# Graph attention and edge messages: three loads with a wait each, head sums moved in the order of work, edge products handed to ScalarE

**Profiler page.** The page is one execution under the profiler, slowest core; times in us unless marked ns, Lnnn a source line. Parts: engine busy times, 40 slices in busy tenths (PEclk is TensorE's granted clock), DMA queues, the critical chain, the costliest instruction groups (busy, mean ns, idle before and its releaser), DMA issues. The chain is left out here.

```text
span 8658.4 us, 94969 instructions
## 1 busy us (share of the span) xinstructions
PE 5155.8 (60%) x17809; PEld 3769.6 (44%) x17809; DVE 5043.3 (58%) x11565; ACT 1684.8 (19%) x4652; POOL 4032.7 (47%) x3802
## 2 busy tenths in 40 slices
PE   5775558244536776676666745552555546777764
PEld 4664338244424444364443544552333343344443
DVE  3332223655549999816664266663666516888854
ACT  0001110000016666613332000000000022333320
POOL 6772000255556666527774106665555434444410
PEclk8886665555559899977776655555776768888875
DMA  4442000144445555504443103334565513222210
GB/s 123 132 132 75 20 37 23 35 72 73 74 101 156 155 154 153 140 32 115 117 117 76 41 8 82 84 84 104 156 164 161 136 50 87 66 65 65 65 31 15
DMA packets 643761, 774.20 MB, mean 89 GB/s; under 512 B 363928, under 2 KB 438394, under 8 KB 643461
## 3 DMA queue, kind: packets, MB, share of 16 engines
q0 software_dynamic: 199632, 519.38, 22.3%
q1 hardware_dynamic: 413275, 253.53, 12.5%
q10 hardware_dynamic: 30816, 0.89, 0.2%
HBM read 652.63 MB, written 50.05 MB: 81 GB/s over the span
## 5 line engine op out<-in xcount | busy, mean ns | idle before, releaser
L797 POOL DMA_INDIRECT aa_rows<-source,aa_idx x516 | 699.4, 1355 | 417.1 <-DMA aa_first<-by_dst_step_first 283.4
L1489 POOL DMA_INDIRECT e_rows<-table_up,e_idx x532 | 543.6, 1022 | 606.3 <-DMA e_rbf<-in_rbf_t 474.6
L812 PE MATMUL aa_sums<-aa_rows,ident 128*128 128x258 f32 x2048 | 623.6, 443 | 298.9 <-ACT aa_rows L836 293.1
L812 PE MATMUL ac_sums<-ac_rows,ident 128*128 128x264 f32 x960 | 400.9, 588 | 547.0 <-DVE ac_rows L898 547.0
L797 POOL DMA_INDIRECT ac_rows<-table_kv,ac_idx x484 | 509.6, 1053 | 414.8 <-DMA ac_first<-by_row_step_first 270.3
L797 POOL DMA_INDIRECT ab_rows<-source,ab_idx x516 | 545.0, 1056 | 198.9 <-issue 152.0
L836 ACT ACTIVATE aa_rows<-aa_rows,aa_score 128x129 f32<-128x129 f32 x2064 | 633.0, 391 | 11.9
L812 PEld LDWEIGHTS aa_sums<-aa_rows,ident 128*128 128x128 f32 x2048 | 409.1, 215 | 513.4 <-ACT aa_rows L836 457.4
L653 POOL DMA_INDIRECT by_dst_slots<-sd_pair,sd_place_i x440 | 446.6, 1015 | 374.4 <-DMA sd_pair<-in_pairs_by_dst 179.1
L356 POOL DMA_INDIRECT e_rows<-in_x,e_idx x532 | 504.7, 949 | 162.1 <-issue 152.5
L812 PEld LDWEIGHTS ac_sums<-ac_rows,ident 128*128 128x128 f32 x960 | 266.6, 291 | 672.8 <-DVE ac_rows L898 612.1
(11 more groups left out here) (473 smaller groups left out, 11863.0 us busy)
## 6 DMA issues: line engine op xcount, KB each, us to landing
aa_here<-own SPq DMA_DIRECT2D x129, 256.0 KB, 3.1
sd_row_r<-by_dst_key_in SPq DMA_DIRECT2D x110, 256.0 KB, 4.6
sd_lo_r<-by_dst_key_in_lo SPq DMA_DIRECT2D x110, 256.0 KB, 5.1
sr_row_r<-by_row_key_in SPq DMA_DIRECT2D x104, 256.0 KB
sr_lo_r<-by_row_key_in_lo SPq DMA_DIRECT2D x104, 256.0 KB
e_attr<-in_ea SPq DMA_DIRECT2D x133, 128.0 KB
ab_here<-own SPq DMA_DIRECT2D x129, 128.0 KB
ac_here<-own SPq DMA_DIRECT2D x121, 128.0 KB, 3.4
```

The source lines that it names most:

```text
L797: pool.indirect_dma_start(out=rows[b][:, j, :], out_offset=None, in_=table, in_offset=bass.IndirectOffsetOnAxis(ap=idx[b][:, j:j + 1], axi ...
L812: nc.tensor.matmul(sums[b % 2][:, g, 0:wide], m.ident[:, :], rows[b][:, j, value + g * wide:value + (g + 1) * wide], start=(j == 0), stop= ...
L1489: pool.indirect_dma_start(out=rows[b][:, j, :], out_offset=None, in_=table, in_offset=bass.IndirectOffsetOnAxis(ap=idx[b][:, j:j + 1], axi ...
```

**Old kernel.**

| what | us |
|---|---|
| time before, median of 3 runs | 8607.15 |
| the profiled execution, its own time | 8660.39 |
| its span | 8658.4 |
| busy PE / DVE / ACT / POOL | 5155.8 / 5043.3 / 1684.8 / 4032.7 |
| aa: gathers on POOL, busy (idle before them) | 699.4 (417.1, of it 283.4 for the loads) |
| aa: VectorE's first product, busy (wait for gathers) | 295.2 (19.2) |
| ab: VectorE's first product, busy (wait for gathers) | 158.3 (220.7) |
| edge_messages: gathers on POOL, busy (idle before them) | 543.6 (606.3) |
| edge_messages: ScalarE's SiLU, wait for TensorE (388 times) | 762.9 |
| edge_messages: VectorE's merge into total, wait for the sums (32 times) | 71.5 |

**Computes.**

```python
# layer 1, once with 4 heads of 128 and once with 1 head of 256
g = xl[src] + xr[dst]
e = einsum('ehc,hc->eh', leaky_relu(g, 0.2), att)
p = exp(e - segment_max(e, dst)[dst])
out = segment_sum((p / segment_sum(p, dst)[dst])[:, :, None] * xl[src], dst)
# layer 2, 8 heads of 32
s = einsum('ehd,ehd->eh', q[row], k[col])
p = exp(s - segment_max(s, row)[row])
out = segment_sum((p / segment_sum(p, row)[row])[:, :, None] * v[col], row)
# layer 3, C = 64
r = silu(silu(silu(edge_rbf @ M1) @ M2) @ M3)
tpw = (r @ M4).reshape(-1, 4, C)
x0, x1 = up0[snd], up1[snd]
m0e = tpw[:, 0] * x0 * sh0[:, None] + tpw[:, 3] * einsum('ecx,ex->ec', x1, sh1) * inv3
m1e = tpw[:, 1][:, :, None] * x0[:, :, None] * sh1[:, None, :] + tpw[:, 2][:, :, None] * x1 * sh0[:, None, None]
msg0, msg1 = segment_sum(m0e, rcv), segment_sum(m1e, rcv)
```

**Patch.** In `attend` the index load has a semaphore of its own (listed) and starts when the gathers of step k-4 have landed, which GpSimd counts in a new second half of its step. The own rows and the first-step marks start when VectorE has the arguments of step k-4. The gathers wait for the indices and for the sum of step k-4. VectorE's head sums (part, and product where there is one) are a function of their own; in ac the rescaling of step k, with the weighing of its rows, now comes ahead of the head sums of step k+1, while aa and ab keep their order. In `edge_messages` by_sh moves from VectorE to ScalarE: per edge tile three activations of 64 columns and the one of 256 for by_sh0, put between the SiLUs (tiles 0 and 1 after the first, tile 2 after the second, tile 3 after the third). VectorE's dot products move from the front of the step to the head of its products.

```diff
@@ attend
         def _(sp):
             def front(k, i, b):
-                sp.wait_ge(sum_s.sem, sum_s.at("sum", k - NB))
+                sp.wait_ge(taken_s.sem, taken_s.at("taken", k - NB))
                 settle(sp)
-                sp.dma_start(idx[b][:, :], o.by_place[:, bass.ds(k * J, J)]).then_inc(loaded[b], 16)
+                sp.dma_start(idx[b][:, :], o.by_place[:, bass.ds(k * J, J)]).then_inc(listed[b], 16)
+                sp.wait_ge(front_s.sem, front_s.at("arg", k - NB))
+                settle(sp)
                 sp.dma_start(here[b][:, :], ...).then_inc(loaded[b], 16)
                 sp.dma_start(first[b][:, :], ...).then_inc(loaded[b], 16)
         def _(pool):
+            pool.sem_inc(taken_s.sem, taken_s.start)
             def front(k, i, b):
-                pool.wait_ge(loaded[b], 48 * (i + 1))
+                pool.wait_ge(listed[b], 16 * (i + 1))
                 pool.wait_ge(sum_s.sem, sum_s.at("sum", k - NB))
...
-            drive(pool, o, front)
+            def back(k, i, b):
+                pool.wait_ge(gathered[b], 16 * J * (i + 1))
+                pool.sem_inc(taken_s.sem, 1)
+            drive(pool, o, front, back)
...
                     products(k + 1, i + (b + 1) // NB, n)
-                    rescale(k, b)
+                    if on_act:
+                        parts(k + 1, n)
+                        rescale(k, b)
+                    else:
+                        rescale(k, b)
+                        parts(k + 1, n)
                     scores(k + 1, n)
@@ edge_messages, ScalarE
             def front(k, i, b):
+                def scaled(j):
+                    for x in range(1, 4):
+                        nc.scalar.activation(by_sh[b % 2][:, j, x - 1, :], rows[b][:, j, x * C3:(x + 1) * C3], ACT.Copy, scale=sh[b][:, j, x:x + 1])
+                    return nc.scalar.activation(by_sh0[b % 2][:, j, :, :].rearrange("p t c -> p (t c)"), rows[b][:, j, :], ACT.Copy, scale=sh[b][:, j, 0:1])
                 for l in range(3):
...
                     nc.scalar.activation(r[l][:, :], z[l % 2][:, 0:GE // 2], ACT.Silu).then_inc(act_f.sem, 1)
-                act.wait_ge(gathered[b], 16 * J * (i + 1))
-                act.wait_ge(loaded[b], 64 * (i + 1))
-                act.wait_ge(dve_b.sem, dve_b.at("m1", k - 2))
-                settle(act)
-                for j in range(J):
-                    ins = nc.scalar.activation(by_sh0[b % 2][:, j, :, :].rearrange("p t c -> p (t c)"), rows[b][:, j, :], ACT.Copy, scale=sh[b][:, j, 0:1])
-                ins.then_inc(act_f.sem, 1)
+                    if l == 0:
+                        act.wait_ge(gathered[b], 16 * J * (i + 1))
+                        act.wait_ge(loaded[b], 64 * (i + 1))
+                        act.wait_ge(dve_b.sem, dve_b.at("m1", k - 2))
+                        settle(act)
+                        scaled(0)
+                        scaled(1)
+                    if l == 1:
+                        scaled(2)
+                scaled(3).then_inc(act_f.sem, 1)
@@ edge_messages, VectorE
-                dve.wait_ge(gathered[b], 16 * J * (i + 1))
-                x = rows[b][:, :, :].rearrange("p j (t c) -> p j t c", t=4)
-                link("by_sh", nc.vector.tensor_tensor(by_sh[b % 2][:, :, :, :], x[:, :, 1:4, :], sh[b][:, :, 1:4].unsqueeze(3).broadcast_to([P, J, 3, C3]), ALU.mult))
+            def dots(k, i, b):
+                dve.wait_ge(act_f.sem, act_f.at("by_sh", k))
                 link("dot2", ...)
                 ... .then_inc(dots_s.sem, 1)
             def products(k, i, b):
-                dve.wait_ge(dve_f.sem, dve_f.at("dot", k))
-                dve.wait_ge(act_f.sem, act_f.at("by_sh0", k))
+                dots(k, i, b)
                 dve.wait_ge(pe_f.sem, pe_f.at("tp", k))
                 dve.wait_ge(pe_b.sem, pe_b.at("sum", k - NB))
                 nc.vector.tensor_tensor(message[b][:, :, 0, :], t[:, :, 0, :], by_sh0[b % 2][:, :, 0, :], ALU.mult).then_inc(dve_b.sem, 1)
+                dve.wait_ge(dots_s.sem, dots_s.at("dot", k))
```

More of the change, by code:

```diff
@@ L768, in attend @@
         sums = [ctx.enter_context(nc.psum_tensor(f"{tag}_sums{b}", [P, banks, 512], F32)) for b in range(2)]
-        loaded = [sem(f"loaded{b}") for b in range(NB)]
+        listed, loaded = [sem(f"listed{b}") for b in range(NB)], [sem(f"loaded{b}") for b in range(NB)]
         gathered = [m.dma_sem(f"{tag}_gathered{b}") for b in range(NB)]
+        taken_s = Stages(sem("taken"), ["taken"])
         scored = ["mixed"] + (["product"] if H > 1 and att is not None else []) + (["part"] if H > 1 else [])
@@ L868, in products, with parts @@
                 theirs = by_head(rows[b][:, :, 0:R])[:, :, :, 0:C] if att is not None else by_head(rows[b][:, :, 0:W])
-                dve.wait_ge(loaded[b], 48 * (i + 1))
+                dve.wait_ge(loaded[b], 32 * (i + 1))
                 dve.wait_ge(gathered[b], 16 * J * (i + 1))
                 link(k, "mixed", nc.vector.tensor_tensor(by_head(mixed[:, :, :]), theirs, mine, ALU.max if att is not None else ALU.mult))
+            def parts(k, b):
                 if att is not None and H > 1:
@@ L914, in _ @@
             products(0, 0, 0)
+            parts(0, 0)
             scores(0, 0)
@@ L1449, in edge_messages @@
         gathered = [m.dma_sem(f"e3_gathered{b}") for b in range(NB)]
-        pe_f, act_f = Stages(sem("mlp"), ["z0", "z1", "z2", "tp"]), Stages(sem("act"), ["r0", "r1", "r2", "by_sh0"])
+        pe_f, act_f = Stages(sem("mlp"), ["z0", "z1", "z2", "tp"]), Stages(sem("act"), ["r0", "r1", "r2", "by_sh"])
         pe_b = Stages(sem("sums"), ["sum"])
-        dve_f = Stages(sem("dve_front"), ["rel", "hot", "by_sh", "dot2", "dot"])
+        dve_f, dots_s = Stages(sem("dve_front"), ["rel", "hot"]), Stages(sem("dots"), ["dot2", "dot"])
         dve_b = Stages(sem("dve_back"), ["tp0", "tp3", "m0", "x0_part", "tp2", "tp1", "m1"])
@@ L1554, in _ @@
         def _(dve):
-            for s in (dve_f, dve_b, merges):
+            for s in (dve_f, dots_s, dve_b, merges):
                 dve.sem_inc(s.sem, s.start)
@@ L1570, in front, with link @@
                 ins.then_inc(dve_f.sem, 1)
-                dve.wait_ge(gathered[b], 16 * J * (i + 1))
-                x = rows[b][:, :, :].rearrange("p j (t c) -> p j t c", t=4)
-                link("by_sh", nc.vector.tensor_tensor(by_sh[b % 2][:, :, :, :], x[:, :, 1:4, :], sh[b][:, :, 1:4].unsqueeze(3).broadcast_to([P, J, 3, C3]), ALU.mult))
+            def dots(k, i, b):
+                def link(name, ins):
+                    ins.then_inc(dots_s.sem, 1)
+                    dve.wait_ge(dots_s.sem, dots_s.at(name, k))
+                dve.wait_ge(act_f.sem, act_f.at("by_sh", k))
                 link("dot2", nc.vector.tensor_tensor(dot[b % 2][:, :, :], by_sh[b % 2][:, :, 0, :], by_sh[b % 2][:, :, 1, :], ALU.add))
-                nc.vector.tensor_tensor(dot[b % 2][:, :, :], dot[b % 2][:, :, :], by_sh[b % 2][:, :, 2, :], ALU.add).then_inc(dve_f.sem, 1)
+                nc.vector.tensor_tensor(dot[b % 2][:, :, :], dot[b % 2][:, :, :], by_sh[b % 2][:, :, 2, :], ALU.add).then_inc(dots_s.sem, 1)
             def products(k, i, b):
```

**Estimate beforehand.** The prediction gave each of four stages its own limit, with GpSimd's gathers pacing ac. Gains of 210 (ac), 20 (ab), 15 (aa) and 5 (edge_messages) sum to 250 us, so 8357 us, range 8255 to 8480.

**Effect.** New time over old: 0.9549, so faster.

The changed kernel takes 8219.09 us (median, 8213.81 to 8240.03) against 8611.53 us for the kernel before (the median of four runs; the 8607.15 us given earlier is that of three): a ratio of 0.9549, 95% interval 0.9528 to 0.957, so 392 us less. The profiled execution has a span of 8216.3 us.

A forecast was written before the change was run, and what follows sets the result against it.

The forecast's parts named there:

- ac: the mechanism: In ac, GpSimd's gathers wait 270.3 us for loads started late; issuing them ahead was to gain about 210 us.
- the order's help: In ac, the earlier weighing takes a 1.2 us head sum out of the cycle of the four buffers.
- the whole discount: In ac, about 210 of the 270 us expected as gain, since the cycle of four buffers still has to close.
- the term that failed: In edge_messages, VectorE loses 126.1 us of by_sh, most of it lost to waits for ScalarE; 5 us of gain.
- the ring of ScalarE and TensorE: In edge_messages, tp, first matmul, SiLU, second, third, tp; about 7.5 to 9.1 us against some 8.2 a step.
- the 90 that the prediction allowed: In edge_messages, the span around the 5 us of gain: between 90 us gained and 90 lost.
- The price of the moved work: In edge_messages on ScalarE, about 0.25 us per activation of 64 columns; four tiles 4.7 us, 3.5 between the SiLUs.
- ab and aa: Attention passes: ab gains 20 us, GpSimd having only 47 to give; aa 15, VectorE waiting 19.2 us for gathers.
- The other side: Edge_messages at 9.7 us a step at TensorE's lower clock loses 200 us, ac gives 140: about 8667; slower 0.07.
- the ring of four buffers: In ac, gather, product, weighing, sum, gather again; it still has to close once loads are issued ahead.

**Why the prediction was too small.**

The direction and the order of the terms were right. The change gives 392 us, the prediction said 250, with a range from 8255 to 8480 us; 8219 lies below it. The main cause of the gain is the stage ac, the attention pass with 8 heads: it took 906.3 us and takes 664.3. There GpSimd's gathers set the pace and stood still for 270.3 us, waiting for loads that were issued only after a sum. Issuing these loads early, alone, cut the stage by 192 us; moving the weighing ahead of the head sums, alone, by 46. The main cause of the miss is the stage `edge_messages`: of the 142 us that the prediction fell short, 79 lie there, 32 in ac, 18 in ab and 20 outside the four stages, while aa gave 7 less than forecast.

**ac: the mechanism right, 32 us too small.** The prediction said that the gathers wait 270.3 us for loads that start too late, and that about 60 us of this would stay because the four buffers go round no faster. After the change GpSimd waits 10.0 us for indices, all of it once, and 13.7 us for sums. What the prediction discounted is what the new order gives: with early loads and the old order GpSimd did wait 58.6 us for the sums and the stage took 713.9 us; with both it took 664.3. The prediction named the order's help, then took off the whole discount all the same.

**edge_messages: the term that failed, 79 us.** VectorE loses by_sh, 126.1 us of work, to ScalarE. The prediction let the ring of ScalarE and TensorE (the wide matmul into tp, first matmul, SiLU, second, third, tp again) hold a step at 7.5 to 9.1 us after the change. It compared this with "some 8.2 that a step takes now", for which it named no row, so "most of the 126 us" was lost and 5 us of gain were left. The new limit was named rightly and the step of the kernel before was mis-sized: 1133.8 us over 131 steps is 8.65 us. The page of the profile had shown it, since GpSimd's busy and idle time in that stage, 543.6 + 606.3 = 1150 us for 133 steps, gives the same 8.65. After the change a step takes 1050.0 / 131 = 8.02 us. The 0.45 us between 8.65 and 8.2 is 59 us of the miss over 132 steps; the rest, some 19 us, is that the ring came out at 8.02 where 5 us of gain put it at about 8.16. What is lost is a third of the 126.1 us and not most: the stage gained 84 us, and 42 went into waits for the ring. The 84 us lie within the 90 that the prediction allowed for this term, near their end.

Before, TensorE waited for VectorE's messages; in the changed kernel it waits for ScalarE's SiLUs instead. Waits in 1000 us of the stage before, and in 930 us of it after (engine, line, releaser: us in total, times, longest):

```profile
PE e_sums L1505 <- DVE e_message L1596: 154.6, 99, 2.8
...
PE e_z L1518 <- ACT e_r L1543: 32.8, 58, 0.6
```

```profile
PE e_z L1535 <- ACT e_r L1565: 155.8, 133, 1.8
```

That the ring holds the step now, and not VectorE, was shown from both sides. With 0.42 us a step taken off VectorE (one of the two additions of dot left out) the stage stays at 1050.9 us and VectorE only waits more, 164 us for the sums where it was 112. With ScalarE's three activations of 64 columns turned into one of 192 the stage falls to 1003.0 us, 7.66 a step, close to the 8.65 - 0.95 = 7.70 that the loss of by_sh would have given without the ring.

How the ring reaches VectorE is seen at a round's end in the changed kernel (start, duration, engine, line, idle before):

```profile
7412.00 0.82 ACT L1558 ACTIVATE e_by_sh<-e_rows,e_sh 128x64 f32<-128x64 f32 x3
7412.23 1.98 PE L1541 MATMUL e_tp<-e_m,e_r 128*128 128x512 f32 x4 [0.26 <-ACT e_r L1565]
...
7414.05 1.89 PE L1522 MATMUL e_sums<-e_message,e_hot 128*128 128x256 f32 x8
...
7416.09 0.42 DVE L1632 TENSOR_TENSOR total<-total,e_sums 128x256 f32 x1 [3.37 <-PE e_sums L1522]
```

The second and the third SiLU come late since the scaled tiles stand ahead of them; tp waits for the third, the last sum of the round stands behind tp on TensorE, and VectorE waits 3.37 us for that sum.

**The price of the moved work: right.** The prediction estimated 0.25 us for an activation of 64 columns and 4.7 us for four tiles. Three of them took 0.81 to 0.83 us in the trace, 0.27 each, and a whole tile 1.13 us (one starts at 7401.07, the next at 7402.20), 4.5 us for four.

**ab and aa: small, as said.** ab, the pass with 1 head, gave 38 us instead of 20: GpSimd's wait for loads there, 37.8 us before, is down to 8.0, its 9.1 us of waits for sums are gone, and the new count cost nothing that shows. aa, the pass with 4 heads, gave 8 of 15; VectorE sets it.

**The other side.** The prediction's way to a slower kernel was a ring at TensorE's lower clock, 9.7 us a step, with only 140 us from ac. The ring stayed at 8.02 in the mean, and ac gave 242. The lower clock did come, but mostly in one step of a round of four. In the round shown the matmuls into tp took 1.98 us before the round's end and 3.43 us in the step after it:

```profile
7405.18 1.98 PE L1541 MATMUL e_tp<-e_m,e_r 128*128 128x512 f32 x4 [0.26 <-ACT e_r L1565]
...
7421.01 3.43 PE L1541 MATMUL e_tp<-e_m,e_r 128*128 128x512 f32 x4 [0.71 <-DVE e_x_part L1620]
```

Just before, TensorE had stood idle for 1.84 and 0.71 us between two small matmuls and tp. The granted clock of that step, 8.70 us from first SiLU to first SiLU, was 0.80; that of the step at 7400.78 us, 7.04 us long, was 1.00.

Of the 392 us, 372 lie in the four stages. The other 20 are not placed: the stretches in between differ by up to 16 us from one profiled execution to another in kernels whose code there is the same.

**What to carry to other kernels.**

A load that shares a wait with others starts at the latest of their conditions; give it the wait of its own reader, and look for the engine that stands still between a free buffer and a transfer that could have been ready. When work moves from the busiest engine to another, ask which ring the other engine is in, and take the length of a step now from the whole stage (last start less first, over the steps), not from a few steps of a timeline: a round's end can be missed. In `edge_messages` before, steps of 7.2 and 8.1 us stood beside one of 10.9 across the round's end. To see which of two engines sets a step, take a little work off each in turn; the one whose cut shows is the limit. If less shows than was cut, as here (47 us where 120 were expected), that tells how far off the next limit is.

**What the hardware showed beside that.**

TensorE's granted clock in ac rose with the loads. Windows of the stage, before (stretch, its length, busy time and count of PE, PEld, DVE, ACT, POOL, granted clock, DMA share, GB/s):

```profile
5987.00:6893.00 906.00, 471.56 (x1190) 328.48 (x1190) 585.47 (x958) 73.46 (x239) 502.40 (x477) 0.71 0.60 160
```

And after:

```profile
5875.00:6539.00 664.00, 407.64 (x1190) 289.32 (x1190) 589.32 (x959) 73.33 (x239) 493.98 (x477) 0.80 0.81 218
```

The granted clock goes from 0.71 to 0.80 in the mean, between the levels 1.2 and 2.4 GHz, while the same matmuls come closer together; with the early loads alone it is 0.76, with the new order alone 0.69. The mean matmul of weighed rows went from 588 to 525 ns:

```profile
L812 PE MATMUL ac_sums<-ac_rows,ident 128*128 128x264 f32 x960 | 400.9, 588 | 547.0 <-DVE ac_rows L898 547.0
```

```profile
L821 PE MATMUL ac_sums<-ac_rows,ident 128*128 128x264 f32 x960 | 349.0, 525 | 364.8 <-DVE ac_rows L909 364.8
```

So TensorE's part of the ring of four buffers got shorter too, which the prediction had not counted. How much of the 242 us this is was not tried.

In aa the gathers became slower, 1355 to 1458 ns in the mean, at no cost, as VectorE sets that stage. The timeline after shows beside what:

```profile
2999.24 2.28 DVE L880 TENSOR_TENSOR aa_mixed<-aa_rows,aa_here 128x2048 f32<-128x2048 f32 x1
3000.52 1.83 POOL L802 DMA_INDIRECT aa_rows<-source,aa_idx  x1 [1.80 <-PE aa_sums L824]
3001.56 2.29 DVE L884 TENSOR_TENSOR aa_mixed<-aa_mixed,att 128x2048 f32<-128x2048 f32 x1
3002.65 2.02 POOL L802 DMA_INDIRECT aa_rows<-source,aa_idx  x1 [0.30 <-issue]
3003.89 2.29 DVE L886 TENSOR_REDUCE aa_part<-aa_mixed 128x16 f32<-128x2048 f32 x1
3004.98 0.95 POOL L802 DMA_INDIRECT aa_rows<-source,aa_idx  x1 [0.30 <-issue]
```

The two gathers that start during a product of two tensors here end only about 0.8 us after that product (3002.35 against 3001.52, 3004.67 against 3003.85); the one beside the reduction, with one input, takes its usual 0.95 us. The Trainium skill (GPSIMD Engine Reference, "1. Specifications") lists GpSimd's SBUF interface as shared with VectorE, with contention from VectorE instructions that have two SBUF inputs; these rows agree. No experiment here isolated it.
